# A quantised feed-forward layer moved into the items of an attention stage

### What is the reference?

```python
def fp4_quant_dequant(x):            # blocks of 16 along the last dim
    scale = jnp.maximum(jnp.max(jnp.abs(xb), axis=-1, keepdims=True) / 6.0, 1e-12)
    idx = jnp.searchsorted(_MID, jnp.abs(xb / scale))
    return _GRID[idx] * jnp.sign(xb / scale) * scale

def fp4_linear(x, w): return einsum('bsk,nk->bsn', fp4_quant_dequant(x), fp4_quant_dequant(w))

xn   = layernorm(x)                                   # 2048 tokens x 128
a    = causal_attention(xn)                           # 16 heads
h    = silu(fp4_linear(xn, w_gate)) * fp4_linear(xn, w_up)     # 352 wide
gate = fp4_linear(h, w_down)
x    = x + a * silu(gate)                             # input of the second layer, normed again
```

### What does the change do?

The fp4 layer has no stage of its own any more. Its pieces are given fixed steps within the 96 steps of the attention items: the weights and the normed input are quantised in pieces of up to 256 columns (VectorE for the scales and the rounding, GpSimd for the two multiplications), their transposes, the two products of a tile, the transposes of its hidden values and the down product take turns with the units of the row maxima in the two banks `p1`. The gate and up products come in four bursts of four tiles, with Silu on ScalarE between the exponentials. The units of the next item are 2 a step over 12 steps now, not 3 a step over 8. The items are written out without loops, the packs of queries and keys go round in a ring of four, the staged values have two buffers, and the parameters and the clearing of the slots are issued during the items. After the items one block applies Silu to the gate, sums, transposes the parameters and norms in four batches.

```diff
--- before.py
+++ after.py
...
+PACK_RING = 4
...
-    cols = slice(4 * T * i, 4 * T * (i + 1))
+    cols = slice(4 * T * (i % PACK_RING), 4 * T * (i % PACK_RING + 1))
...
-    PER = 3
-    MAX_AT = NU // PER
-
-    def units_at(i, s):
-
-        return [(i + 1, u) for u in range(PER * s, PER * (s + 1))] if s < MAX_AT and not last(i) else []
+    XQ = N // ITEMS
+    W_AT = (8, 10, 12, 16, 18, 20)
+    X_AT = (14, 22, 28, 35, 42, 49, 56, 64)
+    WT_AT = (15, 19, 24)
+    UP_AT = (32, 46, 60, 74)
+    TILE_AT = [at + d for at in UP_AT for d in (1, 4, 8, 11)]
+    PIECES = sorted([(at, "w", n) for n, at in enumerate(W_AT)] + [(at, "x", n) for n, at in enumerate(X_AT)])
+
+    def units_at(G, sub):
+
+        found = []
+        for j in range(1, ITEMS):
+            start, per = (0, 3) if j == 1 else (NS * (j - 1) - 3, 2)
+            first_sub = 3 - per
+            if start <= G < start + NU // per and sub >= first_sub:
+                found.append(("max", j, (G - start) * per + sub - first_sub))
+            if sub == 0 and G == start + NU // per:
+                found.append(("top", j, 0))
+        if sub == 0:
+            found += [("wt", 0, n) for n, at in enumerate(WT_AT) if at == G]
+            found += [("xt", 0, n) for n, at in enumerate(X_AT) if at + 4 == G]
+            found += [("up", 0, 4 * b + k) for b, at in enumerate(UP_AT) if at == G for k in range(4)]
+            found += [("turn", 0, t) for t, at in enumerate(TILE_AT) if at + 3 == G]
+            found += [("down", 0, t) for t, at in enumerate(TILE_AT) if at + 4 == G]
+        return found
+
+    RING = [("max", 0, u) for u in range(NU)] + [("top", 0, 0)]
+    RING += [unit for G in range(NS * ITEMS) for sub in range(3) for unit in units_at(G, sub)]
+    RING_AT = {unit: r for r, unit in enumerate(RING)}
...
-        v_now = sb("v_now", [P, 4, TB, 32])
+        v_now = [sb(f"v_now{i}", [P, 4, TB, 32]) for i in range(2)]
...
-            return g.qpack[0:rows, bass.ds(i * 4 * T + r * T + lo, n)]
+            at = (i % PACK_RING * 4 + r) * T + lo
+            return g.qpack[0:rows, at:at + n]
...
+        def bank_free(pe, unit):
+
+            r = RING_AT[unit]
+            if r >= 2:
+                kind, i, n = RING[r - 2]
+                if kind == "max":
+                    pe.wait_ge(sc1_reduced, NU * i + n + 1)
+                if kind == "top":
+                    pe.wait_ge(max_link, 4 * i + 1)
+                if kind == "xt":
+                    pe.wait_ge(x_staged, n + 1)
+                if kind == "wt":
+                    pe.wait_ge(wt_kept, n + 1)
+                if kind == "up":
+                    pe.wait_ge(h_made, n + 1)
+                if kind == "turn":
+                    pe.wait_ge(h_kept, 2 * n + 2)
+                if kind == "down":
+                    pe.wait_ge(y_kept, n + 1)
+            return p1[r % 2]
...
+        def pe_up(pe, t):
+            buf = bank_free(pe, ("up", 0, t))
+            pe.wait_ge(x_staged, t // 2 + 1)
+            pe.wait_ge(wt_kept, 2)
+            x = x_qt[:, P * t:P * t + P]
+            pe.matmul(buf[:, 0, 0:FF], x, wt_gu[:, 0:FF], start=True, stop=True)
+            pe.matmul(buf[:, 1, 0:FF], x, wt_gu[:, FF:2 * FF], start=True, stop=True).then_inc(gu_ready, 1)
+
+        def pe_turn_h(pe, t):
+            buf = bank_free(pe, ("turn", 0, t))
+            pe.wait_ge(h_quant, t + 1)
+            for c, (lo, w) in enumerate(CHUNKS):
+                last = pe.transpose(buf[0:w, 0, P * c:P * c + P], hid_q[:, t % 2, lo:lo + w], g.ident)
+            last.then_inc(h_turned, 1)
+
+        def pe_down(pe, t):
+            buf = bank_free(pe, ("down", 0, t))
+            pe.wait_ge(wt_kept, 3)
+            pe.wait_ge(h_kept, 2 * t + 2)
+            for c, (lo, w) in enumerate(CHUNKS):
+                last = pe.matmul(buf[:, 0, 0:C], hid_t[0:w, t % 2, c, :], wt_dn[0:w, c, :], start=c == 0, stop=c == 2)
+            last.then_inc(y_ready, 1)
...
+                    act.wait_ge(gu_ready, n + 1)
+                    if n >= 2:
+                        act.wait_ge(h_made, n - 1)
+                    act.activation(silu[:, n % 2, :], bank_of(("up", 0, n))[:, 0, 0:FF], ACT.Silu).then_inc(silu_done, 1)
...
+                if kind == "down":
+                    act.wait_ge(y_ready, n + 1)
+                    act.activation(g.gate[:, C * n:C * n + C], bank_of(("down", 0, n))[:, 0, 0:C], ACT.Copy).then_inc(y_kept, 1)
...
+                    if r == 1:
+                        act_units(act, NS * i + s)
...
+        def dve_made(dve, t):
+
+            dve.wait_ge(silu_done, t + 1)
+            if t >= 4:
+                dve.wait_ge(h_normed, t - 3)
+            dve.tensor_tensor(hid[:, t % 4, :], silu[:, t % 2, :], bank_of(("up", 0, t))[:, 1, 0:FF], ALU.mult).then_inc(h_made, 1)
+
+        def dve_tile_scale(dve, t):
+            dve.wait_ge(h_made, t + 1)
+            if t >= 2:
+                dve.wait_ge(h_quant, t - 1)
+            link(dve, dve.tensor_reduce(t_amax[:, :], three(hid[:, t % 4, :]), X, ALU.max, apply_absolute_value=True), h_chain)
+            link(dve, dve.tensor_scalar(t_scale[:, t % 2, :], t_amax[:, :], 1.0 / 6.0, 1e-12, ALU.mult, ALU.max), h_chain)
+            link(dve, dve.reciprocal(t_inv[:, t % 2, :], t_scale[:, t % 2, :]), h_chain)
+            dve.tensor_scalar(t_inv[:, t % 2, :], t_inv[:, t % 2, :], TIES_DOWN, None, ALU.mult).then_inc(h_scaled, 1)
+
+        def pool_tile_norm(pool, t):
+            pool.wait_ge(h_scaled, t + 1)
+            if t >= 2:
+                pool.wait_ge(h_quant, t - 1)
+            pool.tensor_tensor(three(t_work[:, t % 2, :]), three(hid[:, t % 4, :]), spread(t_inv, t), ALU.mult).then_inc(h_normed, 1)
+
+        def dve_tile_round(dve, t):
+            work_, step_ = t_work[:, t % 2, :], t_step[:, t % 2, :]
+            dve.wait_ge(h_normed, t + 1)
+            link(dve, dve.tensor_scalar(step_.bitcast(U32), work_.bitcast(U32), 0x7F800000, None, ALU.bitwise_and), h_chain)
+            link(dve, dve.tensor_scalar(step_, step_, 1.0, STEP_HALF, ALU.max, ALU.mult), h_chain)
+            link(dve, dve.tensor_tensor(work_, work_, step_, ALU.add), h_chain)
+            dve.tensor_tensor(work_, work_, step_, ALU.subtract).then_inc(h_rounded, 1)
+
+        def pool_tile_dequant(pool, t):
+            pool.wait_ge(h_rounded, t + 1)
+            if t >= 2:
+                pool.wait_ge(h_turned, t - 1)
+            pool.tensor_tensor(three(hid_q[:, t % 2, :]), three(t_work[:, t % 2, :]), spread(t_scale, t), ALU.mult).then_inc(h_quant, 1)
...
+        def dve_quantise(dve, G, half):
+
+            for p, (at, _, _) in enumerate(PIECES):
+                if half == 0 and at == G:
+                    dve_piece_scale(dve, p)
+                if half == 1 and at + 1 == G:
+                    dve_piece_round(dve, p)
+            for t, at in enumerate(TILE_AT):
+                if half == 0 and at == G:
+                    dve_tile_scale(dve, t)
+                if half == 1 and at + 1 == G:
+                    dve_tile_round(dve, t)
...
                         sp.wait_ge(packed, PACKED * (i + 1))
+                        after(sp, sc2_ready, i, 4 * NS, (3 - PACK_RING) * 4 * NS)
                         pack(sp, g, i + 2, packed)
+                    if i == 2:
+                        load_transformer_params(sp, g, f.next)
+                    if i == 3:
+                        clear_slots(sp, g)
...
-                pe_item(pe, 0)
-                with pe.Fori(1, ITEMS - 2) as i:
-                    pe_item(pe, i)
-                for i in range(ITEMS - 2, ITEMS):
+                for i in range(ITEMS):
...
+                    here = g.gate[:, 4 * C * b:4 * C * b + 4 * C]
+                    act.activation(here, here, ACT.Silu).then_inc(silu_done, 1)
...
+                    attn, x, gate = group(b)
+                    dve.wait_ge(silu_done, b + 1)
+                    dve.tensor_tensor(gate, gate, attn, ALU.mult).then_inc(gated, 1)
+                    dve.wait_ge(gated, b + 1)
+                    dve.tensor_tensor(x, x, gate, ALU.add).then_inc(added, 1)
+                    dve.wait_ge(added, b + 1)
+                    layer_norm_tiles(dve, chain, g.x, stats, mv, range(4 * b, 4 * b + 4))
+                    dve.tensor_scalar(rstd[:, 4 * b:4 * b + 4], mv[:, 4 * b:4 * b + 4, 1], LN_EPS, None,
+                                      ALU.add).then_inc(eps_done, 1)
...
-                fp4_ffn(nc, g, new_sem, ffn)
-                gated_sum(nc, g, new_sem)
-
-                transformer_params(nc, g, new_sem)
-                normalise(nc, g, new_sem, g.x, g.xn)
...
+                attention_and_ffn(nc, g, stage_sem, x.rearrange("b (n p) c -> p (b n) c", p=P), first, ffn)
+            nc.clear_and_free_semaphores(used)
+            nc.all_engine_barrier()
+            second_layer_input(nc, g, new_sem)
...
```

(156 more changed lines are left out.)

465 lines of the change are left out of this document (135 added, 330 removed).

### Where does the old version spend its time?

How to read it: one execution, slowest core, us unless ns; L and a number is a source line. 1 busy time by engine, 2 the same in 40 slices (tenths; PEclk the granted TensorE clock), 3 DMA queues, 4 the chain that set the end, 5 groups by cost and what they waited for, 6 DMA issues and landing times.

```text
span 1346.0 us, 37717 instructions
## 1 busy us (share of the span) xinstructions
PE 1167.8 (87%) x14934; PEld 699.6 (52%) x14934; DVE 878.5 (65%) x2188; ACT 645.7 (48%) x1193; POOL 346.3 (26%) x332
## 2 busy tenths in 40 slices
PE   5679999999846537899899999999999999999996
PEld 3234333334223325455566666656656656657894
DVE  4667777777257764677676677766767766763634
ACT  3136566566632213554456445565545555434542
POOL 2000000000003331034354344433324423341414
PEclk9579999999977856899899999999989999989999
DMA  3311110000060001000000000000000000033882
GB/s 92 116 37 38 38 33 24 25 28 2 2 197 0 0 0 37 2 2 12 9 22 16 6 24 7 8 5 18 9 4 19 8 3 20 3 111 110 249 274 75
DMA packets 53202, 56.63 MB, mean 42 GB/s; under 512 B 6017, under 2 KB 40125, under 8 KB 53053
## 3 DMA queue, kind: packets, MB, share of 16 engines
q1 hardware_dynamic: 51293, 52.18, 13.0%
q0 software_dynamic: 1024, 2.10, 0.5%
q10 hardware_dynamic: 736, 0.23, 0.1%
HBM read 42.56 MB, written 11.73 MB: 40 GB/s over the span
## 4 chain that ended last, share of the span: by engine, by line
PE 46%; DVE 6%; issue 3%; DMA 2%; POOL 2%; ACT 2%; SPq 1%; POOLq 0%; DVEq 0%; ACTq 0%
PE lt_pa L1193 10%; PE lt_pb L1263 7%; PE lt_pb L1272 6%; PE lt_pn L1213 4%; PE lt_pn L1209 3%; PE lt_pj L1170 2%; DMA moe_sorted_out<-lt_sum_space 2%; PE lt_pst L1231 2%; PE lt_pj L1177 2%; PE lt_pj L1157 2%; PE lt_pb L1253 2%; PE lt_pj L1808 2%; DVE lt_a_m L1469 1%; POOL lt_xs L2131 1%; PE lt_pb L1242 1%
## 5 line engine op out<-in xcount | busy, mean ns | idle before, releaser
L468 ACT ACTIVATE probs<-p 128x512 f32<-128x512 f32 (+3 forms) x384 | 175.7, 491 | 154.2 <-PE p L412 115.4
L490 DVE TENSOR_REDUCE rowmax<-p 128x2 f32<-128x256 f32 (+5 forms) x192 | 176.2, 955 | 71.0 <-PE p L397 70.0
L1469 DVE TENSOR_TENSOR lt_a_m<-lt_pa,g_tri_incl 128x512 f32<-128x512 f32 x192 | 132.6, 690 | 103.8 <-PE lt_pa L1193 103.1
L1193 PE MATMUL lt_pa<-lt_by_parity 32*64 32x128 f32 x3072 | 175.8, 299 | 15.1 <-DVE lt_a_m L1469 11.4
L1193 PEld LDWEIGHTS lt_pa<-lt_by_parity 32*64 32x64 f32 x3072 | 80.6, 132 | 128.4 <-DVE lt_a_m L1469 55.7
L409 PE MATMUL p<-g_qpack,g_kpack 75*128 (+4 forms) x384 | 121.6, 336 | 26.1 <-ACT probs L468 15.8
L1646 POOL TENSOR_TENSOR lt_rstd<-lt_rstd,g_minus_half 128x4 f32<-128x4 f32 x48 | 49.1, 1023 | 368.8 <-DVE lt_rstd L1509 368.8
L394 PE MATMUL p<-g_kpack,g_qpack 72*128 (+4 forms) x384 | 107.7, 354 | 15.3 <-DMA g_kpack<-parts_dram 9.5
L1263 PE MATMUL lt_pb<-lt_y_t,lt_w 128*128 128x512 f32 x192 | 104.3, 647 | 1.1 <-ACT g_attn L1389 1.1
L409 PEld LDWEIGHTS p<-g_qpack,g_kpack 75*128 (+1 forms) x384 | 37.0, 97 | 120.3 <-issue 56.5
L1272 PEld LDWEIGHTS lt_pb<-lt_w,g_attn 128*128 128x128 f32 x768 | 89.4, 192 | 10.5 <-issue 10.5
(11 more groups left out here) (343 smaller groups left out, 2336.9 us busy)
## 6 DMA issues: line engine op xcount, KB each, us to landing
lt_by_parity<-in_L_ffn_routed_w_dram SPq DMA_DIRECT2D x48, 384.0 KB, 4.4
g_qpack<-parts_dram SPq DMA_DIRECT2D x72, 64.0 KB
g_kpack<-parts_dram SPq DMA_DIRECT2D x72, 64.0 KB
moe_sorted_x<-g_zeros SPq DMA_DIRECT2D x6, 512.0 KB, 7.0
lt_w<-in_L_attn_W_dram SPq DMA_DIRECT2D x12, 256.0 KB, 2.8
lt_sum_space<-moe_sorted_x SPq DMA_DIRECT2D x24, 128.0 KB, 4.3
moe_sorted_out<-lt_sum_space SPq DMA_DIRECT2D x24, 128.0 KB, 4.3
parts_dram<-probs SPq DMA_DIRECT2D x6, 256.0 KB, 3.5
```

The source lines that it names most:

```text
L468: act.activation(probs[:, 4 * (s % 2) + r, P * j:512], p2[n % 2][:, P * j:512], ACT.Exp).then_inc(exp_done, 1)
L490: dve.tensor_reduce(rowmax[:, h:h + n, qt], src, X, ALU.max).then_inc(sc1_reduced, 1)
L1193: last = pe.matmul(pa[64 * par:64 * par + 64, bank, P * slot:P * slot + P], k_t[k % 2][rows_, CH * ch:CH * ch + CH], qz[k % 2][rows_, par: ...
L1469: dve.tensor_tensor(a_m[:, ch % 2, :, :, :, :].rearrange("p b s w i -> p b (s w) i"), pa[:, :, 0:VAR * CH].rearrange("p r (v i) -> p r v i ...
```

### How fast was the old version?

| | |
|---|---|
| measured time | 1348.96 us (1347.09 to 1356.26) |
| the profiled execution | 1347.68 us, span 1346.0 us |
| busy over the span | PE 87%, PE weight load 52%, VectorE 65%, ScalarE 48%, GpSimd 26% |
| attention items | from about 74 to 377 us, 37 us for an item |
| fp4 layer, sum, parameters and norm | 377 to 506.9 us |
| mean granted clock of TensorE | 0.925 of full speed |

### What was predicted before the run?

The first layer was taken as busy TensorE in attention items (92%), then an fp4 stage chained over four engines. 1349 us, minus 110 for the stage, plus 50 in the items, made about 1289 us, range 1262 to 1315 us.

### Faster or slower?

The edit saved 3.4% of the run time.

The changed kernel took 1303.99 us, the median of 4 runs (1301.08 to 1304.65), against 1348.22 us before. The ratio is 0.9655, 95% interval 0.9615 to 0.9696: 3.5% faster, 15 us later than the 1289 us that were forecast, and inside the range.

A forecast was written before the change was run, and what follows sets the result against it.

The forecast's parts named there:

- The way to a slower time: Attention items: VectorE's chains and shared banks run in series with the scores, adding 130 us, about 1369 us; slower: 0.01.
- The stage and the block: After the items: the 130 us fp4 stretch goes, a sum-and-norm block of about 20 us returns, so 110 us go.
- TensorE's work in the items: Attention items: TensorE's 62.71 us of fp4 work shrink to 45 to 50 us at full clock, lengthening items nearly as much.
- The stalls: Attention items: VectorE's lateness stops TensorE now and then, plus table loads; all growth, with TensorE's work, taken as 50 us.
- the crowding of the tiles and the two shared banks: Items 3 to 6: tiles crowd and share two banks with units, so VectorE's lateness sometimes stops TensorE; no separate size.
- Filling waits: Attention items: part of the added work fills waits for ScalarE, as the 37 us last item without units suggests; unsized.
- The table loads: Attention items: Silu between exponentials costs about eight table loads of 1.3 us on ScalarE.

### Why was the prediction right about the gain and too low in the items?

**The main cause.** The kernel is 3.5% faster because a stage of 129.5 us, in which TensorE was busy for less than half the time (62.71 us), is gone and only 20.2 us of it stand behind the items now: 109.3 us less. The items gave 63.0 us of that back. With the fp4 pieces left out of the new items the kernel took 1228.34 us and the items 287.7; so the pieces cost 74.3 us there, and the new placing of the 24 row-maximum units of an item returned 14.4 us (bare items of 302.1 us with three units a step, 287.7 with two). The rest of the kernel behind the norm took 839.1 us before and 840.5 after. The way to a slower time that was named, items that grow by 130 us, did not come. From the old items to the new: 299.0 + 3.1 - 14.4 + 74.3 = 362.0 us, where the 3.1 lies between the old items and the bare ones with the old placing. The forecast did not count the placing at all: against bare items the fp4 pieces cost 74.3 us and not 50, and that only 63.0 us show, and the time came out 15 us from the forecast, is in part luck.

**The stage and the block: right.** The prediction took 110 us away, made of 130 us less about 20 for the new block. Measured: 109.3 us, and a block of 20.2 us.

**TensorE's work in the items: right.** The forecast said that 62.71 us of TensorE's work at a clock of 0.71 would be 45 to 50 us at full clock. TensorE's busy time rose by 51.8 us over the items without the pieces (264.5 to 316.2), of which about 5 us are stretches at the lower clock. Over the old items it rose by only 43.3 us (from 272.9), because the new placing took 8.5 us of TensorE's busy time away at an equal count of products (bare items: 272.9 us with three units a step, 264.5 with two).

**The stalls: this term was mis-sized.** The prediction put the whole growth of the items at 50 us and it was 63.0, because it took the stops by VectorE and the table loads to be offset by work that fills waits for ScalarE. Waits for ScalarE were filled, 15.8 to 7.6 us, but TensorE's waits for VectorE went from 2.8 to 31.5 us, and its idle time rose by 19.7 us net. It did name the crowding of the tiles and the two shared banks, but priced VectorE by its average load, 75 us more on 202 in 303 us. The load even came out lower, 50.5 us more (253.2 of 362.0 us busy), and the waits came all the same: the average says nothing of when an engine is late. One place, VectorE first, then TensorE in the changed kernel:

```profile
start us, us, engine line op out<-in xcount [idle before <-releaser]
...
326.37 2.09 DVE L630 TENSOR_REDUCE rowmax<-p 128x1 f32<-128x896 f32 x2
328.38 0.28 DVE L709 TENSOR_SCALAR xq_step<-xq_work 128x256 uint32<-128x256 uint32 x1
...
329.83 0.34 DVE L750 TENSOR_SCALAR tile_step<-tile_work 128x352 uint32<-128x352 uint32 x1
...
331.44 0.53 DVE L753 TENSOR_TENSOR tile_work<-tile_work,tile_step 128x352 f32<-128x352 f32 x1
331.88 2.08 DVE L630 TENSOR_REDUCE rowmax<-p 128x1 f32<-128x896 f32 x2
```

```profile
start us, us, engine line op out<-in xcount [idle before <-releaser]
...
329.88 0.80 PE L522 MATMUL p<-g_qpack,g_kpack 75*128 75x512 bf16 x2
333.02 0.90 PE L467 MATMUL p<-g_ident,hid_q 128*128 128x128 f32 x3 [2.33 <-DVE rowmax L630]
333.85 1.94 PE L537 MATMUL po<-probs,v_now 128*32 128x512 f32 x8
```

A reduction ends at 328.4 us and the next starts 3.5 us later, because a piece of the input and a tile are rounded between them in the same step (328.38 to 331.97 us). The next work in TensorE's order needs the bank that this reduction frees; it waits 2.33 us for the bank, and then works at a lower clock, as the next answer shows; the values that take 1.06 us elsewhere (eight products) take 1.94 us. With only 16 of the 352 columns of each tile rounded, the kernel took 1291.9 us, which is 6 us (by the ratios to the kernel before) to 12 us (by the medians) faster than the changed kernel, for 15.7 us less of VectorE's work.

```profile
core 0: us, PE busy (x) PEld busy (x) DVE busy (x) ACT busy (x) POOL busy (x), PEclk, DMA share, GB/s
301.00:304.00 3.00, 3.00 (x10) 1.77 (x11) 0.52 (x1) 2.09 (x3) 0.00 (x0) 1.00 0.33 94
304.00:307.00 3.00, 2.93 (x13) 1.48 (x11) 1.33 (x3) 1.36 (x5) 0.00 (x0) 1.00 0.31 100
...
331.00:334.00 3.00, 0.98 (x7) 0.62 (x11) 2.92 (x4) 0.43 (x2) 0.78 (x1) 0.82 0.00 0
334.00:337.00 3.00, 3.00 (x14) 0.64 (x11) 0.08 (x1) 1.10 (x3) 0.00 (x0) 0.61 0.00 0
```

**Filling waits: right only where the units are missing.** The prediction drew on the last item, which ran without units in 37 us. There it held: the twelve steps that end in it, in which three tiles are turned and multiplied down and two of them quantised, take 32.7 us against 30.0 for the bare items, 2.8 us more. In the stretches of twelve steps with units and tiles it failed: one with three tiles and the gate and up products of four takes 50.0 us against 35.5, both at full clock.

**The table loads: not the price that was named.** Eight loads of 1.28 us did come. With the exponential in place of Silu, which needs none, the kernel took 1302.3 us, no clear gain: TensorE is busy for 5.93 of 6 us with the four tiles' products around one such load, and what was gained went to the clock (below). The Trainium skill ("ScalarE: Activation LUTs", What ACT_TABLE_LOAD costs) gives 1283 ns for a load, and this trace has 1.28 us; it adds a drain of 1380 ns to each switch, and here the activation before the load ends at 307.23 us, the load begins at 307.25, and the first exponential starts at 308.55, so no such drain is seen.

**The clock within the items: not in the prediction.** Before, the clock stayed at full speed, 2.4 GHz, through the items from 88 us on. In the changed kernel it falls to 1.2 GHz in three places, at waits such as the one above and one of 2.35 us for the last row maximum at 346 us; in the items behind 88 us the stretches below full speed sum to 17 us and cost up to 6.8 us. The Trainium skill ("TensorE: Matmul & The Clock Gate", HAM oscillation — how this bites in real kernels) tells of kernels in which waits between groups of matmuls throttle TensorE so that the next group starts cold; the trace agrees at three of the fourteen waits of 0.9 us or more in these items, and not at the other eleven.

The clock also hides what most of the single edits tried on the changed kernel gave. An estimate of what it takes is the span times one minus the mean granted clock (an upper bound, as stretches at the lower clock in which TensorE waits lose nothing). Means over the four executions of each kernel, in us:

| kernel | span | lost to the clock | the rest |
|---|---|---|---|
| changed kernel | 1301.6 | 81.0 | 1220.5 |
| operands of the products in bf16 | 1302.2 | 101.9 | 1200.3 |
| rounding on 16 of 352 columns | 1289.7 | 79.6 | 1210.1 |
| exponential for Silu, no table loads | 1300.7 | 84.5 | 1216.1 |
| transpose of the row maxima a third of a step later | 1302.6 | 85.6 | 1216.9 |

By the last column the work taken from TensorE (22.3 us in the products) was worth 20 us here, the rounding taken from VectorE 10, the table loads and the later transpose 4 each; the single executions of a kernel lie within 4.1 us of each other in it, so that the two small ones are not clear of the spread. With the products in bf16 the kernel took 1304.96 us, no less than the changed one, because the clock took back what the products gave. The later transpose cut the waits for the finished row maxima from 12.1 to 2.1 us, and all waits for VectorE only from 31.5 to 24.5; the time was 1304.96 us as well. So no single one of these carries the growth of the items.

That the smaller volume makes the clock fall is what the rows suggest: with the products in bf16 it falls at six of the ten longer waits behind 240 us. Three of these six are waits between the gate and up products, which the longer products had filled; the other three stand in the changed kernel too, and there only one of them comes with a fall. It wasn't tried by filling such waits with useless work, and how much of the 74.3 us could be won with the clock held up is open. Likewise the 14.4 us of the new placing are measured on items without fp4 pieces; in the full kernel it wasn't undone alone.

### What carries over to other kernels?

Moving a badly used stage into another one cost here its work at full speed on the bound engine, plus the waits at which an in-order helper engine was late; price those step by step, where two additions meet in the same step, and not by the helper's average load. Look for slots that are free: in the last item the ends of three tiles cost 2.8 us. Placing the helper's work evenly is worth trying by itself: it gave 14.4 us on items without the fp4 pieces. Where TensorE's clock falls now and then, work taken from it may be given back as clock: look at the mean clock of every execution before reading the time.

### What was not expected of the hardware?

A wait of TensorE of 1 to 2.5 us within an otherwise busy stretch was followed several times by some microseconds at the lower clock, and often it wasn't: of 14 waits of 0.9 us or more in the items of the changed kernel three were, and with the products in bf16 six of the ten behind 240 us (at two of these the clock fell before the wait had ended). That decides over 6 us in twelve steps: the same twelve took 56.06 us at a mean clock of 0.97 and, with less work for TensorE, 62.17 us at 0.70. In the burst of the changed kernel from 301 to 307 us, the clock stays at 1.00, with the fp32 products keeping TensorE busy for 5.93 us of these six across ScalarE's table load.
